# Five fp32 tiles moved to the first chunk of a graph pass, its epilogue reordered, and loads of x and constants put later

**Trace summary.** The page is one execution under the profiler, slowest core; times in us unless marked ns, Lnnn a source line. Parts: engine busy times, 40 slices in busy tenths (PEclk is TensorE's granted clock), DMA queues, the critical chain, the costliest instruction groups (busy, mean ns, idle before and its releaser), DMA issues. The chain is left out here.

```text
span 2368.1 us, 33689 instructions
## 1 busy us (share of the span) xinstructions
PE 2301.6 (97%) x12860; PEld 1974.5 (83%) x12860; DVE 2038.7 (86%) x2711; ACT 1606.6 (68%) x2047; POOL 275.3 (12%) x323
## 2 busy tenths in 40 slices
PE   8999998999999999999999889999999799999997
PEld 5888876788888888888888779999998699999996
DVE  5878997999988888888899888888888689999995
ACT  6777775777777666677777666666667566666664
POOL 1000012111000000000043401111111111111111
PEclk9999999999999999999999999999999899999999
DMA  9999997899999999999999744444444345544440
GB/s 385 399 361 363 388 345 274 331 365 375 382 379 380 345 345 341 343 377 378 363 358 365 278 134 145 143 146 147 147 146 143 126 141 150 152 150 148 150 132 14
DMA packets 108141, 623.73 MB, mean 263 GB/s; under 512 B 12752, under 2 KB 13136, under 8 KB 50640
## 3 DMA queue, kind: packets, MB, share of 16 engines
q1 hardware_dynamic: 103344, 608.22, 71.1%
q0 software_dynamic: 4640, 13.38, 1.7%
HBM read 613.16 MB, written 8.39 MB: 262 GB/s over the span
## 5 line engine op out<-in xcount | busy, mean ns | idle before, releaser
L648 DVE TENSOR_TENSOR low_ring<-raw_ring,high_ring 128x2048 fp32r<-128x2048 f32 x439 | 1001.0, 2290 | 152.1 <-ACT high_ring L1104 92.9
L1104 ACT ACTIVATE high_ring<-raw_ring 128x2048 fp32r<-128x2048 f32 x320 | 611.2, 1915 | 204.8 <-PE psum L475 200.0
L470 PE MATMUL psum<-high_ring,xs 128*128 128x512 f32 x1280 | 505.7, 395 | 0.0
L471 PE MATMUL psum<-high_ring,xs 128*128 128x512 f32 x1280 | 498.6, 389 | 0.0
L1262 ACT ACTIVATE pt_h<-psum 128x512 fp32r<-128x512 f32 x512 | 296.2, 599 | 283.3 <-PE psum L582 272.5
L965 DVE TENSOR_TENSOR pt_l<-psum,pt_h 128x512 fp32r<-128x512 f32 x512 | 341.5, 687 | 109.6 <-ACT pt_h L1262 103.1
L570 PE MATMUL psum<-pt_h,xs 128*128 128x256 f32 x2048 | 421.5, 289 | 2.3 <-DVE pt_l L965 2.2
L475 PE MATMUL psum<-low_ring,xs 128*128 128x512 f32 x1280 | 344.5, 391 | 8.7 <-DVE low_ring L648 8.7
L570 PEld LDWEIGHTS psum<-pt_h,xs 128*128 128x128 f32 x2048 | 334.1, 190 | 12.4 <-DVE pt_l L965 7.6
L553 PE MATMUL psum<-xs,q_h 128*128 128x512 f32 x1024 | 305.9, 421 | 17.7 <-DVE q_l L943 12.2
L953 DVE CUSTOM_DVE_ANT_0 ring<-psum,ring 128x1024 f32<-128x1024 f32 x256 | 312.1, 1219 | 5.9 <-PE psum L553 5.9
(11 more groups left out here) (153 smaller groups left out, 2027.5 us busy)
## 6 DMA issues: line engine op xcount, KB each, us to landing
raw_ring<-in_adj_t_dram SPq DMA_DIRECT2D x320, 1024.0 KB, 5.0
ring<-in_adj_dram SPq DMA_DIRECT2D x256, 512.0 KB, 3.8
raw_ring<-in_adj_r_dram SPq DMA_DIRECT2D x64, 1024.0 KB, 6.0
raw_ring<-in_adj_dram SPq DMA_DIRECT2D x63, 1024.0 KB, 7.0
x_d<-tmp_r POOLq DMA_DIRECT2D x16, 256.0 KB, 5.1
xr<-x_d POOLq DMA_DIRECT2D x8, 256.0 KB, 7.3
h_d<-hy POOLq DMA_DIRECT2D x16, 128.0 KB, 2.3
x_s<-x_d POOLq DMA_DIRECT2D x16, 128.0 KB, 4.5
```

The costliest lines, as they stand in the source:

```text
L470: nc.tensor.matmul(o, xs[p % 2][:, 0, u, :], high[:, j, :], start=(u == 0), stop=False)
L471: nc.tensor.matmul(o, xs[p % 2][:, 1, u, :], high[:, j, :], start=False, stop=False)
L648: nc.vector.tensor_tensor(flat(low_tile(T)), raw_tile(T), flat(high_tile(T)).bitcast(fp32), ALU.subtract).then_inc(low_made, 1)
L1104: nc.scalar.activation(flat(high_tile(T)), raw_tile(T), ACT.Copy).then_inc(high_made, 1)
```

**Timings so far.**

| what | value |
|---|---|
| median time of 3 runs | 2372.83 us |
| time of the profiled execution | 2369.87 us |
| its span | 2368.1 us |
| busy TensorE / VectorE / ScalarE / GpSimd | 2301.6 / 2038.7 / 1606.6 / 275.3 us |
| TensorE busy from 10 to 60 us | 9.49 + 8.60 + 13.56 + 14.29 = 45.94 of 50 us |
| TensorE busy from 60 to 340 us | 280.00 of 280 us |
| TensorE busy from 450 to 1340 us | 889.94 of 890 us |
| bytes moved | 623.73 MB, mean 263 GB/s |

**Computes.**

```python
# layer 0: both directions, each divided by its degrees
X_in  = (A   / rowsum(A))   @ X @ W_in
X_out = (A.T / rowsum(A.T)) @ X @ W_out
x = layernorm(x + X_in + X_out)
# layer 1: alpha * A with 1 - alpha on the diagonal, by its row sums
x = layernorm(x + relu((inv_deg[:, None] * A_prime @ x) @ W.T + b))
# layer 2: two Chebyshev layers: L @ x, 2 * L @ (L @ x) - x, three weights each, elu
x = layernorm(x + elu(cheb(elu(cheb(x, A, W0, b0)), A, W1, b1)))
# layer 3: two attention layers, masked by A > 0
x = layernorm(x + agnn_twice(x, A))
```

**Change tried.** Tiles 125 and 127 are no longer whole and get a low part. Tiles 130, 131, 132, 134 and 135, in the first chunk of pass 1, are whole: no high and no low part, four fp32 matmuls each with the normed rows as weights. In the epilogue of that chunk one pair of adds moves into the end of the sweep, the other steps change places, and two transposed copies move to the next chunk. The last parts of x are requested after tiles 4 and 9 (before: 2 and 5), the constants after tile 21 has landed (before: 5).

```diff
-    WHOLE = (0, 1, 2, 113, 116, 119, 122, 125, 127)
+    WHOLE = (0, 1, 2, 113, 116, 119, 122)
+
+    WHOLE_NEXT = (130, 131, 132, 134, 135)
...
+        X_AFTER = {0: 1, 4: 2, 9: 3}
...
-        CONSTS_AFTER = 5
+        CONSTS_AFTER = 21
...
-                if T in (0, 2, 5):
-                    load_x(1 + (0, 2, 5).index(T))
+                if T in X_AFTER:
+                    load_x(X_AFTER[T])
...
-                pe.wait_ge(high_made, T + 1)
+                o = psum[:, c % 2, :]
+                if T in WHOLE_NEXT:
+                    pe.wait_ge(ys_ready, g + 1)
+                    landed(pe, T)
+                    for j in range(KT):
+                        u = g * KT + j
+                        last = nc.tensor.matmul(o, in_ys(g)[:, j, :], raw_tile(T)[:, j * CH:(j + 1) * CH],
+                                                start=False, stop=(u == NT - 1))
+                    last.then_inc(mm_done, 1)
+                    return
+                pe.wait_ge(high_made, highs(T))
...
                 if T in (123, 125):
                     add_out(4 if T == 123 else 5)
+                if T == 126:
+                    in_degrees(slice(6 * TPC, 7 * TPC))
+                    add_out(6)
...
                         if g == 0:
-                            in_degrees(slice(6 * TPC, NT))
-                            add_out(6)
+                            in_degrees(slice(7 * TPC, NT))
+                        if g == 1:
+                            add_in(4)
+                        if g == 2:
+                            add_out(7)
                         if 3 <= g < 7:
                             split_low(g + 1)
                         if 2 <= g < 6:
                             in_norm(g + 2)
-                        if g == 2:
-                            add_out(7)
                         if 1 <= g < 5:
-                            add_in(g + 3)
                             in_moments(g + 3)
+                        if 1 <= g < 4:
+
+                            add_in(g + 4)
                         continue
...
             def high(T):
+                if T in WHOLE_NEXT:
+                    return
                 landed(act, T)
...
-                        if 4 <= g:
-                            in_columns(g)
                         if 3 <= g < 7:
                             in_split(g + 1)
+                        if 5 <= g < 7:
+                            in_columns(g - 1)
                         continue
+                    if c == NCH + 1 and g < 2:
+                        in_columns(6 + g)
...
-            pool.wait_ge(tile_in[CONSTS_AFTER], 16)
+            landed(pool, CONSTS_AFTER)
```

More of the change, by code:

```diff
@@ L171, in build_gnn_stack, with highs @@
         X_PARTS = (slice(0, 2), slice(2, 8), slice(8, 16), slice(16, NT))
+        X_AFTER = {0: 1, 4: 2, 9: 3}
         X_SPLIT = {2: slice(0, 8), 6: slice(8, 16), 12: slice(16, NT)}
-        CONSTS_AFTER = 5
+        CONSTS_AFTER = 21
         def lows(T):
-            return T + 1 - len([i for i in WHOLE if i <= T])
+            return T + 1 - len([i for i in WHOLE + WHOLE_NEXT if i <= T])
+        def highs(T):
+            return T + 1 - len([i for i in WHOLE_NEXT if i <= T])
         def in_rows(c):
@@ L452, in multiply @@
                 p, k = divmod(c, NCH)
-                if k == 0:
+                if k == 0 and T not in WHOLE_NEXT:
                     pe.wait_ge(xs_low, NCH * (p - 1) + g + 1)
+                if c == NCH + 1 and g == 0:
+                    pe.wait_ge(xs_low, NCH)
                 if g == 0:
@@ L463, in multiply @@
                         pe.wait_ge(agg_dve, upto(DVE_KINDS, c - 2))
-                pe.wait_ge(high_made, T + 1)
+                o = psum[:, c % 2, :]
[9 more added lines that the diff above has]
+                pe.wait_ge(high_made, highs(T))
                 high, low = high_tile(T), low_tile(T)
-                o = psum[:, c % 2, :]
                 for j in range(KT):
@@ L644, in low @@
             def low(T):
-                if T in WHOLE:
+                if T in WHOLE or T in WHOLE_NEXT:
                     return
-                ve.wait_ge(high_made, T + 1)
+                ve.wait_ge(high_made, highs(T))
                 nc.vector.tensor_tensor(flat(low_tile(T)), raw_tile(T), flat(high_tile(T)).bitcast(fp32),
```

**Estimate beforehand.** TensorE was taken to set the pace in the passes, idle at the turn waiting for VectorE. Gains of 5 + 2 + 1.5 = 8.5 us (first chunk, clock, start) gave 2364.5 us, range 2359 to 2370.

**After the run.** New time over old: 0.9925, so faster.

The changed kernel takes 2353.78 us (2353.23 to 2354.83, four runs) against 2372.63 us before: ratio 0.9925, 95% interval 0.9913 to 0.9937. The profiled executions differ by 15.0 us of span (2368.1 to 2353.1); that of before was one of its quicker ones (2369.87 us where 15 later runs gave a median of 2371.87 us) and that of after the longest of its four (2354.83 us), so the traces account for 15 us.

The account below looks back on a forecast made before the run.

Parts of the forecast that it names:

- some 6 us a link instead of 7: Epilogue chain at the turn to pass 1: norm, moments and power still follow one another, some 6 us a link.
- a wait of some 4 us for the low part of tile 133: First chunk of pass 1: tile 133 still waits some 4 us for its low split from VectorE.
- a first chunk that ends 5 us earlier: Pass 1: the first chunk ends about 5 us earlier, with all whole tiles paid.
- the forecast's 5 + 2 us for the turn: Turn from fourth sweep to pass 1: 5 us from the first chunk, 2 us from the clock staying up.
- Behind the turn: After the turn into pass 1: TensorE is the limit, so what is won stays.
- the five low splits: First chunk's epilogue chain: taking five low splits out frees about 11 us of VectorE time; the chain shrinks by less.
- The price of the whole tiles: TensorE: whole tile 3.37 us, split 2.74 us; five more cost about 3.2 us, two fewer give 1.3 us back.
- The clock: TensorE at the turn: a shorter idle stretch should keep the granted clock up, about 2 us more.
- The start: Between 10 and 60 us: later loads of x and constants let tiles 3 to 12 land sooner, 1.5 us.
- The way to a slower kernel: Sweep's end: low splits for 125 and 127 plus moved add make VectorE late, 2375 us; slower by over 0.2%: 0.06.

**Why the forecast had the direction right and the size wrong.**

The forecast was 2364.5 us, within 2359 to 2370; measured were 2353.78 us.

**Main cause: the power on GpSimd, not only VectorE's freed time.** The forecast carried over the old duration of every step of the epilogue's chain (norm, moments, power, norm), among them 3 us for the power. From that came "some 6 us a link instead of 7" (a link runs from one variance to the next), a wait of some 4 us for the low part of tile 133, and a first chunk that ends 5 us earlier. That step failed. The four powers of the first chunk took 2.98 us before, each started 0.17 us behind the start of a 128 x 2048 low split on VectorE; after the change the first three start behind an add that reads PSUM, and took 1.01 us. A link became 4.16 us instead of 6.95 us, tile 133 did not wait, and the time from tile 128 to tile 136 fell from 40.5 to 30.3 us.

What shows it: with two spare powers ahead of each of the four powers in the changed kernel, and nothing else altered, a link took 6.12 us, TensorE waited 4.58 us for tile 133, and the kernel took 2362.48 us. That is the forecast's link, its wait, and nearly its time. So most of the 10.7 us by which the forecast was too high goes back to the length of the power. The run puts it at 8.7 us, which is somewhat too much: from the variance to the result it needs 3.5 us, where it was 3.1 us before. The fourth power of that run is 2 us longer than the forecast had it; the norm behind it is ready at about 410 us, while TensorE is still on tile 134, so it is not what TensorE waits for.

In the two traces the forecast's 5 + 2 us for the turn stand against 11.3 us: tile 136 starts 12.8 us earlier, 1.5 us of them from the start of the kernel. Behind the turn the forecast counted nothing, as TensorE was to be the limit there; 2.2 us more arise, 1.4 us of them where TensorE no longer waits for VectorE ahead of the products with w1.

**Why the power is quick or slow.** In the first chunk of the five traces without spare powers it goes by what VectorE starts right ahead of it: 2.98 us behind a 128 x 2048 split, 1.38 us behind a 128 x 512 split, 1.01 us behind the add or with VectorE idle, the last also in the changed kernel with all low splits of the first chunk put back (2361.56 us). Even in the kernel before, two powers near the sweep's end (at 344.64 and 353.38 us) took 1.01 us: there the split started 0.46 and 0.6 us after the power. VectorE bears these durations out: where its norm waits for the power, it starts 0.03 to 0.04 us behind the power's end (at 407.40 us before, at 389.75 and 396.15 us with the whole tiles alone). The split reads two SBUF tensors, the add one tensor from SBUF and one from PSUM. The Trainium skill's GPSIMD Engine Reference, section Specifications, states that GpSimd shares its SBUF interfaces with VectorE and contends with VectorE instructions that have two SBUF inputs; the trace agrees, 2.98 against 1.01 us. That the power waits for the split's end rather than runs slowly beside it is read from the sums, and not shown by itself: behind the large split 2.11 us of it are left and 0.87 us come on top, behind the small one 0.52 us and 0.86 us. The time on top is the same, however long the split still runs.

**Order and whole tiles.** The forecast put the gain on the five low splits. Both halves matter: against 2371.87 us before, the whole tiles alone (with 125 and 127 split) gave 8.2 us, everything without the five whole tiles 10.3 us, all together 18.1 us. The links tell why neither suffices. In the old link the split on VectorE and the long power on GpSimd ran side by side. With the split out and the power kept long a link took 6.12 us, with the split in and the power short 6.36 us, with both changed 4.16 us, and then the norm starts without a wait for the power. By the trace without the five whole tiles, 4.1 us of its gain arise before tile 128 and 3.6 us in the first chunk; how much of these 3.6 us is the short power and how much the rest of the order was not separated.

**The price of the whole tiles** was right: 3.43 us each where 3.37 us were read. **The clock** was right in kind: it was granted in full from 380 to 420 us after, where before it was between 0.70 and 0.96 in three of the four 5 us stretches from 395 to 415 us. It was worth some 3 us where 2 us were forecast, an estimate from the trace of before: the low matmuls and the transposed copy behind the two long waits took 2.58 us each time, and 1.29 us at 418.25 us with the clock back in full; the high matmuls behind them lost some 0.7 us more.

**The start** was forecast at 1.5 us; the later loads alone took the kernel from 2371.87 to 2368.63 us, 3.2 us with a wide interval (0.7 to 5 us), 1.8 us in the traces. All six traces together say more: the first of these two powers near the sweep's end starts at 344.64 and 345.36 us in the two with the old loads, and at 341.60, 342.03, 342.69 and 343.10 us in the four with the later ones, 2.6 us earlier in the mean. By these traces the start was counted about 1 us too low. In the trace with the whole change 1.1 us are lost again at tile 26, where the constants now arrive.

**The way to a slower kernel**, that the two new low splits at the sweep's end make VectorE late, did not come about: TensorE had no gap from 340 to 420 us.

**What to carry to other kernels.**

A small GpSimd step on a chain should be priced with what VectorE does at its start: look through the trace for instances of the same instruction with other durations, and at their neighbours. Where a long VectorE instruction with two SBUF inputs stands right behind the producer, putting a short one that reads PSUM between them made the step three times as fast here, without removing any work. Where the step and the other engine's own work run side by side, shortening one alone gains little: here a link fell from 6.95 to 6.12 or 6.36 us with one of them changed, and to 4.16 us with both. When an instruction is taken out of a chain, also ask what it had been slowing on the other engines; old durations hold only with their old neighbours.

**What the runs showed of the hardware.**

The same power of 128 x 4 elements took 1.01 us behind an add that reads PSUM or with VectorE idle, and 1.38 or 2.98 us behind a short or a long VectorE instruction with two SBUF inputs. TensorE's clock (2.4 GHz in full) fell to its half, 1.2 GHz, for a while after some of the waits only: four low matmuls, 1.07 us at the full clock, took 2.08 us behind idle times of 3.15, 3.46 and 4.58 us, but 1.20 us behind 1.91 us; with the later loads alone 1.36 us behind 3.15 us and 1.48 and 1.59 us behind 1.87 and 1.88 us; with the five tiles split again 1.19 us behind 3.00 us and 2.07 us behind 2.89 us. The length of the gap alone doesn't tell which it will be.
